# Making the bf16 residuals of layer one's keys on TensorE and ScalarE instead of VectorE and GpSimd

## The edit

In layer one the negated identity `lessb` is multiplied with `hi` and then with `mid` and added to the key bank in PSUM, so that the bank holds the rest; ScalarE copies all three parts from PSUM. `kv_dve` and `kv_pool` go, with the tile `kres`. `lessb` is made at the start, and TensorE waits for it ahead of its first product. A key bank is free once `lo` is copied. The last product with `mid` of a chunk is placed in the next chunk, behind its first keys; the last `lo` copy too. VectorE keeps the units. GpSimd's rows of ones wait for the last `hi` of their chunk instead of its `lo`.

```diff
@@ kv_pe
-                e.wait_ge(sem(f"kv_lo{half}" if L else f"kv_res{half}"), c + 1)
+                e.wait_ge(sem(f"kv_lo{half}"), c + 1)
@@
-        def kv_act_mid(e, i, s, half):
-            c = 2 * i + s
-            e.wait_ge(sem(f"kv_res{half}"), c + 2)
-            e.activation(kb(s, half, 1), kres(half), ACT.Identity).then_inc(sem(f"kv_mid{half}"), 1)
-
-        def kv_pe_less(e, i, s, half, part):
-
-            e.wait_ge(sem(f"kv_{('hi', 'mid')[part]}{half}"), 2 * i + s + NCH + 1)
+        def kv_pe_less(e, L, i, s, half, part):
+
+            e.wait_ge(sem(f"kv_{('hi', 'mid')[part]}{half}"), 2 * i + s + NCH * L + 1)
             e.matmul(PS[:, 4 + half, :], lessb[:, :], kb(s, half, part), start=False, stop=(part == 1),
                      skip_group_check=True).then_inc(sem(f"kv_res{half}"), 1)
 
-        def kv_act_rest(e, i, s, half, part):
-
-            e.wait_ge(sem(f"kv_res{half}"), 2 * (2 * i + s) + NCH + 1 + part)
-            e.activation(kb(s, half, part), PS[:, 4 + half, :], ACT.Identity, bias=col(CBK + half))\
+        def kv_act_rest(e, L, i, s, half, part):
+
+            e.wait_ge(sem(f"kv_res{half}"), 2 * (2 * i + s + NCH * L) + part)
+            e.activation(kb(s, half, part), PS[:, 4 + half, :], ACT.Identity, bias=col(CBK + half) if L else 0.0)\
                 .then_inc(sem(f"kv_{('hi', 'mid', 'lo')[part]}{half}"), 1)
+
+        def kv_pe_first(e, i, s, between=None):
+            c = 2 * i + s
+
+            def parts(place):
+                if place == 0 and c:
+                    kv_pe_less(e, 0, (c - 1) // 2, 1 - s, 1, 1)
+                if place:
+                    kv_pe_less(e, 0, i, s, place // 3, 0 if place % 2 else 1)
+                if between:
+                    between(place)
+
+            kv_pe(e, 0, i, s, parts)
@@ kv_act
             kv_act_hi(e, 0, i, s, 0)
+            if c:
+                kv_act_rest(e, 0, (c - 1) // 2, 1 - s, 1, 2)
             kv_act_values(e, 0, i, s, 0)
+            kv_act_rest(e, 0, i, s, 0, 1)
             kv_act_hi(e, 0, i, s, 1)
-            kv_act_mid(e, i, s, 0)
+            kv_act_rest(e, 0, i, s, 0, 2)
             kv_act_values(e, 0, i, s, 1)
-            kv_act_mid(e, i, s, 1)
-
-        def kv_dve(e, i, s, between=None):
-            c = 2 * i + s
-            for half in range(2):
-                if between and half == 0:
-                    between(0)
-                e.wait_ge(sem(f"kv_hi{half}"), c + 1)
-                e.wait_ge(sem(f"kv_lo{half}"), c + 1)
-                e.tensor_tensor(kres(half), PS[:, 4 + half, :], kb(s, half, 0), ALU.subtract)\
-                    .then_inc(sem(f"kv_res{half}"), 1)
-                if between:
-                    between(1 + half)
-            if between:
-                between(3)
-
-        def kv_pool(e, i, s):
-            c = 2 * i + s
-            for half in range(2):
-                e.wait_ge(sem(f"kv_mid{half}"), c + 1)
-                e.tensor_tensor(kb(s, half, 2), kres(half), kb(s, half, 1), ALU.subtract)\
-                    .then_inc(sem(f"kv_lo{half}"), 1)
+            kv_act_rest(e, 0, i, s, 1, 1)
@@ pool
             for i in range(4, 8):
                 for s in range(2):
-                    kv_pool(pool, i, s)
-                    pool.wait_ge(sem("kv_lo1"), 2 * i + s + 2)
+                    pool.wait_ge(sem("kv_hi1"), 2 * i + s + 1)
                     at_pool_ones(pool, s, i - 4)
@@ vector
             mark(dve.memset(col(51), -ROUND))
-            kv_dve(dve, 0, 0)
+            dve.wait_ge(sem("ld_ident"), 16)
+            dve.tensor_scalar(lessb[:, :], identf[:, :], -1.0, None, ALU.mult).then_inc(sem("c_identb"), 1)
@@
             for i in range(4, 8):
                 for s in range(2):
-                    kv_dve(dve, i, s, early_units(at_dve_unit, dve, i, s, (0, 2, 5, 6, 8)))
+                    early = early_units(at_dve_unit, dve, i, s, (0, 2, 4, 6, 8))
+                    for place in range(4):
+                        early(place)
@@ tensor
             pe.wait_ge(sem("ld_wkv0"), 32)
-            kv_pe(pe, 0, 0, 0)
+            pe.wait_ge(sem("c_identb"), 1)
+            kv_pe_first(pe, 0, 0)
@@
             for i in range(4, 8):
                 for s in range(2):
-                    kv_pe(pe, 0, i, s, early_units(at_pe_unit, pe, i, s, (0, 2, 4, 6, 8)))
+                    kv_pe_first(pe, i, s, early_units(at_pe_unit, pe, i, s, (0, 2, 4, 6, 8)))
+            kv_pe_less(pe, 0, 7, 1, 1, 1)
             pe.wait_ge(sem("at_zero"), 1)
-            pe.wait_ge(sem("kv_res0"), NCH + 1)
-            pe.wait_ge(sem("kv_res1"), NCH + 1)
+            pe.wait_ge(sem("kv_lo0"), NCH + 1)
+            pe.wait_ge(sem("kv_lo1"), NCH + 1)
             at_pe(pe, 0)
```

More of the change, by code:

```diff
@@ L423, in kv_credits @@
             for half in range(2):
-                e.sem_inc(sem(f"kv_res{half}"), 1)
                 e.sem_inc(sem(f"kv_lo{half}"), 1)
@@ L1017, in ssm_pe @@
             e.wait_ge(sem("ssm_bcp"), 3)
-            e.wait_ge(sem("c_dve"), 3)
+            e.wait_ge(sem("c_dve"), 2)
             def spread_b(n):
@@ L1042, in between @@
                     if place == 0 and not first:
-                        kv_pe_less(e, *((i, 0) if s else (i - 1, 1)), 1, 1)
+                        kv_pe_less(e, 1, *((i, 0) if s else (i - 1, 1)), 1, 1)
                     if place == 1:
                         spread_c(n, more)
-                        kv_pe_less(e, i, s, 0, 0)
+                        kv_pe_less(e, 1, i, s, 0, 0)
                     if place == 2:
-                        kv_pe_less(e, i, s, 0, 1)
+                        kv_pe_less(e, 1, i, s, 0, 1)
                     if place == 3:
-                        kv_pe_less(e, i, s, 1, 0)
+                        kv_pe_less(e, 1, i, s, 1, 0)
                 kv_pe(e, 1, i, s, between)
                 if not more:
-                    kv_pe_less(e, i, s, 1, 1)
+                    kv_pe_less(e, 1, i, s, 1, 1)
             spread_b(0)
@@ L1111, in slot @@
                 if not first:
-                    kv_act_rest(e, *((i, 0) if s else (i - 1, 1)), 1, 2)
+                    kv_act_rest(e, 1, *((i, 0) if s else (i - 1, 1)), 1, 2)
                 kv_act_values(e, 1, i, s, 0)
-                kv_act_rest(e, i, s, 0, 1)
+                kv_act_rest(e, 1, i, s, 0, 1)
                 kv_act_hi(e, 1, i, s, 1)
@@ L1117, in slot @@
                     decays(n + 1, (0, 1))
-                kv_act_rest(e, i, s, 0, 2)
+                kv_act_rest(e, 1, i, s, 0, 2)
                 kv_act_values(e, 1, i, s, 1)
-                kv_act_rest(e, i, s, 1, 1)
+                kv_act_rest(e, 1, i, s, 1, 1)
                 if not more:
-                    kv_act_rest(e, i, s, 1, 2)
+                    kv_act_rest(e, 1, i, s, 1, 2)
             copy_b(0, 0)
@@ L1760, in _ @@
             pool.wait_ge(sem("c_pool"), 3)
-            kv_pool(pool, 0, 0)
             ln_pool(pool, 0)
-            kv_pool(pool, 0, 1)
-            with pool.Fori(1, 4) as i:
-                for s in range(2):
-                    kv_pool(pool, i, s)
             pool.wait_ge(sem("q_stored"), 3 * 16)
@@ L1812, in _ @@
                     act.activation(acoef[:, :], acoef[:, :], ACT.Exp).then_inc(sem("c_exp"), 1)
+            kv_act_rest(act, 0, 7, 1, 1, 2)
             at_act(act, 0)
@@ L1833, in _ @@
             dve.tensor_scalar(bpad[:, 128:128 + 2 * VEC], bvec, bvec[:, 0:1], None, ALU.subtract).then_inc(sem("bias_made"), 1)
-            dve.wait_ge(sem("ld_ident"), 16)
             dve.tensor_copy(identb[:, :], identf[:, :]).then_inc(sem("c_identb"), 1)
@@ L1838, in _ @@
             ln_half(dve, 0, 1)
-            kv_dve(dve, 0, 1)
             ln_dve(dve, 0)
-            kv_dve(dve, 1, 0)
             q_dve(dve, 0)
-            kv_dve(dve, 1, 1)
             dve.wait_ge(sem("ld_small"), 16 * 7)
             dve.tensor_copy(bcsel[:, :], bcself[:, :]).then_inc(sem("c_dve"), 1)
-            dve.tensor_scalar(lessb[:, :], identf[:, :], -1.0, None, ALU.mult).then_inc(sem("c_dve"), 1)
             mark(dve.tensor_scalar(cols[:, CNR:CNR + 4], cols[:, CMR:CMR + 4], -1.0, 1.0, ALU.mult, ALU.add))
@@ L1851, in _ @@
             dve.tensor_scalar(acoef[:, :], acoef[:, :], -1.0, None, ALU.mult).then_inc(sem("c_dve"), 1)
-            with dve.Fori(2, 4) as i:
-                for s in range(2):
-                    kv_dve(dve, i, s)
             for i in range(4, 8):
                 for s in range(2):
-                    kv_dve(dve, i, s, early_units(at_dve_unit, dve, i, s, (0, 2, 5, 6, 8)))
+                    early = early_units(at_dve_unit, dve, i, s, (0, 2, 4, 6, 8))
+                    for place in range(4):
+                        early(place)
             dve.wait_ge(sem("kv_vcopied"), 4 * NCH + 2)
@@ L1898, in _ @@
             m.then_inc(sem("bias_ps"), 1)
-            kv_pe(pe, 0, 0, 1)
-            pe.wait_ge(sem("c_identb"), 1)
+            kv_pe_first(pe, 0, 1)
+            pe.wait_ge(sem("c_identb"), 2)
```

(13 more changed lines are left out.)

## The program it belongs to

```python
def _L0_xattn_ref(query_states, key_value_states, wq, wk, wv, wo, rel_bias):
    ...
    q = shape(query_states @ wq, T)          # T = 256
    k = shape(key_value_states @ wk, S)      # S = 4096, 16 heads of 16
    v = shape(key_value_states @ wv, S)
    bias = compute_bias(rel_bias, T, S)
    scores = jnp.einsum('bhtd,bhsd->bhts', q, k) + bias
    weights = jax.nn.softmax(scores, axis=-1)
    attn = jnp.einsum('bhts,bhsd->bhtd', weights, v)
    ...
    return attn @ wo
```

## Where the time went without the edit

| | before |
|---|---|
| median of 3 runs | 1294.77 us (1293.56 to 1297.86) |
| profiled execution | 1295.67 us, span 1293.8 us |
| mean granted TensorE clock | 0.958 |
| busy: TensorE | 1206.0 us (93%) |
| busy: VectorE | 1005.5 us (78%) |
| busy: ScalarE | 880.0 us (68%) |
| busy: GpSimd | 630.0 us (49%) |
| chain that ended last, by engine | PE 71%, issue 10%, ACT 8%, DVE 6%, DMA 2%, POOL 2% |

### One profiled run, no edit

One profiled execution on the slowest core, in us unless ns is written; L12 is line 12 of the kernel. 1 busy time (PEld: TensorE's weight loads), 2 busy tenths in 40 slices (PEclk: granted clock), 3 DMA queues, 4 the chain that ended last, 5 costly groups with the idle time before them and its releaser, 6 DMA issues.

```text
span 1293.8 us, 25302 instructions
## 1 busy us (share of the span) xinstructions
PE 1206.0 (93%) x8907; PEld 626.3 (48%) x8907; DVE 1005.5 (78%) x2237; ACT 880.0 (68%) x1154; POOL 630.0 (49%) x348
## 2 busy tenths in 40 slices
PE   7989899999999999979999869999999999998886
PEld 4656444444454446525555531344444444445443
DVE  3437799999999993259999659889888888893676
ACT  3434467667667767548888365689889898897623
POOL 2236513223371040009888137477777777776600
PEclk9999899999999999989999985799999999998998
DMA  6887696676566411104666778145445354400000
GB/s 200 282 261 238 188 202 157 139 187 149 136 147 124 91 15 68 42 0 150 223 218 209 189 210 172 26 75 100 83 85 99 71 98 89 78 1 26 1 1 16
DMA packets 98926, 156.82 MB, mean 121 GB/s; under 512 B 9552, under 2 KB 56400, under 8 KB 98304
## 3 DMA queue, kind: packets, MB, share of 16 engines
q1 hardware_dynamic: 95600, 147.65, 46.2%
q10 hardware_dynamic: 3216, 7.71, 2.0%
HBM read 112.37 MB, written 42.95 MB: 120 GB/s over the span
## 4 chain that ended last, share of the span: by engine, by line
PE 71%; issue 10%; ACT 8%; DVE 6%; DMA 2%; POOL 2%; SPq 1%; ACTq 0%; POOLq 0%; DVEq 0%
PE PS L634 17%; PE PS L584 17%; PE PS L615 16%; PE PS L313 7%; PE PS L322 4%; ACT Pz L756 3%; ACT Pz L754 1%; PE PS L463 1%; POOL Pz L408 1%; PE PS L608 1%; PE PS L905 1%; ACT PS L1102 1%; DVE Pz L677 1%; ACT Pz L375 1%; DMA k_parts<-Pz 1%
## 5 line engine op out<-in xcount | busy, mean ns | idle before, releaser
L756 ACT ACTIVATE Pz<-PS 128x1024 f32<-128x1024 f32 x488 | 475.2, 1020 | 149.7 <-PE PS L615 146.8
L584 PE MATMUL PS<-Kz,Qz 96*128 96x512 bf16 x1024 | 365.2, 400 | 18.6 <-DMA Qz<-q_parts 7.9
L677 DVE CUSTOM_DVE_ANT_0 Pz<-PS,Tz 128x512 bf16<-128x512 f32 x512 | 329.0, 689 | 50.1 <-PE PS L584 49.7
L774 POOL TENSOR_TENSOR Pz<-Pz 128x1024 int32<-128x1024 int32 x128 | 302.8, 2366 | 121.6 <-ACT Pz L756 121.2
L615 PE MATMUL PS<-Qz,Kz 99*128 99x256 bf16 x2048 | 313.4, 276 | 15.2 <-ACT PS L760 9.5
L674 DVE TENSOR_REDUCE mx<-PS 128x1 f32<-128x512 f32 x448 | 289.8, 687 | 22.6 <-PE PS L584 22.0
L634 PE MATMUL PS<-Pz,Vz 128*17 128x256 f32 x4096 | 274.0, 386 | 2.7 <-POOL Pz L774 2.5
L615 PEld LDWEIGHTS PS<-Qz,Kz 99*128 99x128 bf16 x2048 | 190.2, 98 | 139.8 <-issue 46.1
L584 PEld LDWEIGHTS PS<-Kz,Qz 96*128 96x128 bf16 x1024 | 99.2, 98 | 174.4 <-DVE mx L677 73.6
L634 PEld LDWEIGHTS PS<-Pz,Vz 128*17 128x17 f32 x4096 | 94.7, 97 | 138.2 <-issue 71.4
L1238 POOL TENSOR_SCALAR Tz<-Pz 128x1024 bf16<-128x1024 int32 x16 | 58.0, 3628 | 150.9 <-DMA Pz<-in_mask_pieces 150.9
(11 more groups left out here) (232 smaller groups left out, 1315.9 us busy)
## 6 DMA issues: line engine op xcount, KB each, us to landing
k_parts<-Pz SPq DMA_DIRECT2D x192, 128.0 KB
Kz<-k_parts SPq DMA_DIRECT2D x64, 384.0 KB, 4.8
Kz<-k_parts SPq DMA_DIRECT2D x64, 256.0 KB, 5.6
Vz<-v_ones SPq DMA_DIRECT2D x56, 272.0 KB, 6.1
v_ones<-Pz SPq DMA_DIRECT2D x16, 544.0 KB, 3.9
Kz<-k_parts SPq DMA_DIRECT2D x64, 128.0 KB, 6.0
Pz<-in_mask_pieces SPq DMA_DIRECT2D x16, 512.0 KB, 7.1
Pz<-in_ctxT SPq DMA_DIRECT2D x16, 512.0 KB, 4.3
```

The lines of the kernel that those rows point to most:

```text
L584: e.matmul(PS[:, unit_bank(L, k, u) if bank is None else bank, :], Qz[0:ROWS, o:o + 128], Kz[b][0:ROWS, hh, c * CH:c * CH + CH], start=Tru ...
L677: e.tensor_tensor_reduce(junk[:, u % 3, :], ps, masks[:, tt, c * CH:c * CH + CH], 1.0, LOWEST, ALU.add, ALU.max, to).then_inc(sem("at_seen ...
L756: m = e.activation(probs(i), PS[:, 2 * (i % 2):2 * (i % 2) + 2, :].rearrange("p a n -> p (a n)"), ACT.Exp)
L774: e.tensor_tensor(to, to, shown[:, i // 2:i // 2 + 1, :].broadcast_to([128, HG, T]), ALU.mult)\
```

## Timing with the edit

New time over old: 1.0073, so slower.

| | before | changed |
|---|---|---|
| median | 1294.16 us (1292.41 to 1297.86, 4 runs) | 1304.66 us (1303.21 to 1305.34, 4 runs) |
| ratio, 95% interval | | 1.0073 [1.0053, 1.0093] |
| profiled execution, span | 1295.67 us, 1293.8 us | 1303.21 us, 1301.4 us |
| mean granted TensorE clock | 0.958 | 0.961 |
| busy: TensorE, VectorE | 1206.0, 1005.5 us | 1216.3, 981.4 us |

The changed kernel is slower: over the whole span VectorE and GpSimd have 24 and 36 us less to do, TensorE 10 us more, and the time follows TensorE. The profiled pair of executions differs by 7.5 us; the medians by 10.5 us, and the interval of the ratio is 7 to 12 us.

The account below looks back on a forecast made before the run. TensorE was taken to set the first stage's time: 13.6 + 1.0 + 1.6 - 5.0 - 1.3 = plus 9.9 us, giving 1304 us, range 1297 to 1310, with chance 0.87 of being slower.

Parts of the forecast that it names:

- The price of a product: First stage, TensorE: 64 added bf16 products of 512 columns at 0.213 us, 13.6 us, plus 1 us for waits on copies.
- TensorE's products follow one another for 151 us, and every one added is paid: First 151 us: TensorE is an unbroken chain, a half chunk every 3.45 us, so each added product costs its full time.
- Minus 5 us from the wait for stores: Around the 4.55 us gap ahead of 70.93 us: longer chunks ask less of the DMA engines, so 5 us come back.
- Plus 1.6 us for the start behind the identity: Kernel start: TensorE waits for the identity until about 9.0 us, where its first product started at 7.5: plus 1.6 us.
- Minus 1.3 us at the end of the stage: Stage end: GpSimd's memset of ones starts earlier, easing a 2.54 us wait, but the last residual must come first: minus 1.3 us.
- Put at nothing: First stage: relieving VectorE and GpSimd, whose work hangs off TensorE's chain without holding it, returns nothing by itself.
- the rival that I had named: First stage held by stores and loads: products fill idle time, freed VectorE helps, about 1294 us; 0.10 for within 0.3%.

## Afterwards

### Why the prediction was right on the time, and where its sum was not

**The direction and the size: right.** I had forecast 1304 us, slower by 9.9 us, because TensorE sets the time of the first stage and gets 64 more products there, while the work taken from VectorE and GpSimd hung beside its chain. Measured: 1304.66 us, ratio 1.0073 [1.0053, 1.0093]. The main cause is the time of the added products on TensorE, and it is shown: with 63 unread products put into the kernel before at the same places, and the residuals left where they were, it took 1306.74 us, ratio 1.009 [1.0071, 1.0109]; with the changed kernel's products cut from 512 to 128 columns, all copies and waits kept, it took 1298.73 us. VectorE and GpSimd did 24 and 36 us less, and of that only about 1 us and 2.3 us came back, in two places told below.

**The price of a product: right.** I had 0.213 us each and 1 us in all for waits on ScalarE's copies. From the keys of chunk 8 on, a chunk takes 9.49 us against 8.63 us, four times 0.216 us, with no wait for a copy until the last chunk. The Trainium skill, TensorE: Matmul & The Clock Gate, section Back-to-back issue gap, has 518 cycles from one product to the next for 512 columns and 134 for 128, if a product is isolated: an estimate of 0.216 and 0.056 us at 2.4 GHz; the traces show 0.216 and 0.05 to 0.06 us, and agree. The same section has 131 ns for sustained pairs of a weight load and a 512-column product; these products, set one by one between the kernel's others, do not show it.

**"TensorE's products follow one another for 151 us, and every one added is paid": wrong for the first eight chunks.** It holds from chunk 8 on: with the unread products in the last eight chunks alone the time rose by 5.8 us (3.1 to 8.5), against 6.9 us for 32 x 0.216. With 32 of them in the first eight chunks alone it rose by 2.8 us (0.5 to 5.2). By its trace the eight products in chunks 1 and 2, 1.7 us, cost 0.4 us, since they fill idle time that the kernel before has there, and the twenty from chunk 3 on, 4.3 us, cost 3.8 us by the keys of chunk 9. Between 40 and 85 us TensorE does stand, but nearly as long with more work: ScalarE waits for the stores of keys and values to land, and TensorE behind it. With context loads a quarter as large ScalarE's waits for stores fell from 10.0 to 1.1 us (30 to 90 us), TensorE did not wait at all, chunk 8 began at 80.64 us instead of 85.14 us, and the kernel took 1298.76 us. So the loads beside the stores have a say in when chunk 8 begins. The Trainium skill, DMA: Bandwidth & Descriptors, section Latency and other measured facts, has HBM access at 0.2 us on average and 2 us at high load; the runs here agree in direction only (a store of values landed after 5.3 us instead of 7.0 us), as no row separates that latency from queueing.

**Minus 5 us from the wait for stores: the mis-sized term.** In the kernel before TensorE has one gap of 4.55 us, because ScalarE waits for stores; I took it and the slow instructions behind it as nearly all won back by a slower pace. Between the keys of chunk 3 and of chunk 8 the kernel before takes 40.93 us, 6.5 us more than five chunks of 6.89 us; the changed one takes 43.57 us, 4.8 us more than five chunks of 7.75 us. Only 1.7 us came back, and even that is in doubt. Counted to the keys of chunk 9, the two kernels without added products up to chunk 8 lose 6.5 and 7.1 us, and the four with full ones 4.8 (the changed kernel), 6.8 (the wait for the identity moved), 6.3 (products alone) and 6.0 us (products in the early half). What differs is the shape of the waits. The slow products behind the 4.55 us gap were run at the lower of TensorE's two clocks: its granted clock is 0.50 from 72 to 74 us, as it is behind gaps of 2.98 to 3.84 us in three kernels with unread products. The changed kernel's gaps, 0.16 to 1.26 us each, left it at 1.00 from 60 to 90 us.

**Plus 1.6 us for the start behind the identity: seen, but not shown to be paid.** The first product did start 1.75 us later. With the wait moved behind the first keys it started at 7.44 us, and chunk 8 began at 85.44 us all the same, the first scores at 165.74 us instead of 165.50 us; the median was 1304.67 us, with runs from 1297.55 to 1306.38 us. In that one execution the head start is lost in the wait for stores, which was a single one of 3.26 us, with the lower clock behind it; by the times, whose interval is 6 us wide, it stays open.

**Minus 1.3 us at the end of the stage: right in kind, too small.** From the last chunk's keys to the first scores it is 13.93 us instead of 15.37 us, with five of the added products, 1.1 us, in this stretch: 2.5 us won. The kernel with the products alone, with four of them there, takes 16.01 us, so 2.3 us are due to the work moved. GpSimd no longer makes `lo`, so its ones are ready, and TensorE's 2.54 us of waiting for them are gone, while the wait ahead of the stage's last units, 1.49 us before, for VectorE's cleared bank, is now 1.95 us, for the last residual.

**Put at nothing: idle time ahead of chunk 3, and a wait at 97 us.** From the first product to the keys of chunk 3 the kernel before takes 32.90 us and the changed one 32.32 us, with eleven products, 2.4 us, more in it: 3.0 us won. In the kernel before TensorE stood 0.95 and 0.82 us for the normalised rows, which VectorE made behind the two subtractions of chunk 1; with the products alone one wait of 0.52 us is left, and in the changed kernel none. From the last values of chunk 1 to the keys of chunk 2 it is 4.93 us before, 3.78 us with the products alone and 2.82 us changed, each of the latter two with one added product in it: 2.3 us won, of which 1.4 us are gaps that products fill with VectorE as busy as before, and about 1 us is the freed VectorE's, where I had booked nothing. The first chunk took 0.6 us less besides, which is luck as far as the runs show: its first twelve instructions took 6.59 us in the kernel before, 6.12 us in the one with products in the late half alone, 5.97 us in the changed one and 5.15 us with the products alone, and no product stands among them. The wait of 0.65 us at 97 us for VectorE's maximum went, 0.9 us with what it drew behind it, but it is absent as well in all three kernels with unread products, where VectorE was not freed. So the rival that I had named, products that fill idle time which then does not occur again, holds ahead of chunk 2, for other idle time than I had in mind.

**The balance of the profiled pair,** from the fixed points and 0.216 us a product: start +1.75, 64 products +13.8, start of the stage to chunk 3 -3.0, chunks 3 to 8 -1.7, chunks 8 to 15 -0.9, the end -2.5; together +7.6 us, the measured difference. My sum had +1.6, +13.6 and +1.0 on one side and -5.0 and -1.3 on the other. The large term was right and carries the result; the terms given back were in part the wrong ones, and their errors went both ways. That the forecast of 9.9 us came so close to the 10.5 us of the medians is in part luck.

**What stays open.** The pair of profiles differs by 7.6 us and accounts for all of it ahead of the first scores; the medians differ by 10.5 us. The profiled execution of the changed kernel is the shortest of its four runs, that of the kernel before is longer than its median, and the stretch behind the first scores differs by up to 3.4 us between executions, so the 3 us need no further cause, but no run places them. The readings by stretches rest on one execution of each kernel, and the same instructions began chunk 8 at 81.33 and at 83.21 us. Why the kernel with shortened products lost more in the early waits (chunk 8 at 87.80 us) was not tried; its trace has two long gaps, of 2.50 and 3.34 us, with the granted clock at 0.50 behind each, where the other kernels have one or none.

### What to carry to other kernels

Before moving work to an engine, ask whether it is the one that is back to back: 64 products of 0.216 us on TensorE outweighed 60 us of work taken from VectorE and GpSimd, for little of which TensorE had waited. Price the change stretch by stretch: the same product cost its full 0.216 us where only TensorE set the pace, and, by the medians, about 0.09 us (2.8 us for 32) in the early chunks, where TensorE already had gaps to fill. Check each gap by adding the work alone: it showed that a gain which looked like that of the freed VectorE came for more than half (1.4 of 2.3 us) from filled gaps. One idle gap in front of an instruction is one execution's form of such a limit: do not book it as won; ask what the stretch as a whole would take with other work in it, from a fixed point before it to a fixed point behind it, and put the latter behind any stretch at the lower clock.

### What the runs showed of the hardware that was not expected

Adding work to the busiest engine did not take much off a wait for transfers. The seven executions with full context loads began chunk 8 between 81.33 and 87.80 us: the two without added products ahead of it at 81.33 and 83.21 us, the four with 31 or 32 full ones between 83.85 and 85.44 us, and the one with 31 short ones last of all.

Behind a long gap TensorE ran at its lower clock, and behind the changed kernel's short ones it did not. First the kernel before behind its long gap, then the changed kernel around the longest of its short ones (the columns are: stretch, its length, busy us of PE, PEld, DVE, ACT and POOL, granted clock, DMA share, GB/s):

```profile
72.00:74.00 2.00, 2.00 (x6) 1.57 (x5) 0.19 (x1) 0.00 (x0) 1.10 (x1) 0.50 0.63 217
```

```profile
72.00:74.00 2.00, 0.74 (x4) 0.56 (x4) 0.00 (x0) 1.94 (x7) 0.00 (x0) 1.00 0.90 225
```

Behind the 4.55 us gap twelve instructions took 5.24 us instead of 3.44 us.

Taking 384 KB off each 512 KB context load took all waits of TensorE away up to 157 us, while the DMA engines were still busy 84% of the time from 40 to 85 us (before: 88%, changed kernel: 88%):

```profile
40.00:85.00 45.00, 45.00 (x162) 28.11 (x161) 6.95 (x13) 24.82 (x73) 0.00 (x0) 1.00 0.84 250
```

This is the kernel with small context loads. For the changed kernel the line reads:

```profile
40.00:85.00 45.00, 41.52 (x142) 24.83 (x144) 5.65 (x10) 22.45 (x66) 0.00 (x0) 1.00 0.88 270
```

The kernel with products in the late half alone, with full context loads, had:

```profile
40.00:85.00 45.00, 41.16 (x130) 25.83 (x129) 14.35 (x21) 18.99 (x61) 11.54 (x11) 0.92 0.84 259
```

The same mean share of 0.84 went with 45.00 us of TensorE's time in one kernel and with 41.16 us in another: the mean share does not tell whether stores land in time.
